# Value products of the second unit in blocks of four chunks, and one key chunk moved out of the prologue

## What was changed

The second unit of a pair no longer multiplies two chunks in each of its four stages; it multiplies chunks 0 to 3 in stage 0, 4 to 7 in stage 2 and none in stages 1 and 3. The second key chunk of a pair is projected in the pair's own first stage instead of in the last stage of the pair before, for the first pair instead of in the prologue. The extras, exponentials, masks and the other steps of VectorE get other places, and scores of even chunks wait in every pair for the copy of their keys.

```diff
--- before.py
+++ after.py
@@ -32,7 +32,6 @@
 RUN = 512
 RUNS = B * S // RUN
 SLOW = 1024
-EARLY = 4
 MASKED = -1.0e30
 LOWEST = -3.0e38
 EPS = 1e-5
@@ -47,10 +46,11 @@
 
 
 
-
-EXTRA = {(0, 0): (("V", 0, 3), ("K", 0, 2)), (0, 1): (("X", 0, 0), ("K", 0, 3)),
-         (1, 0): (("V", 1, 0),), (1, 1): (("X", 1, 0), ("V", 1, 1)), (1, 2): (("K", 1, 0),),
-         (1, 3): (("V", 1, 2), ("K", 1, 1))}
+PRODUCTS = (((0, 1), (2, 3), (4, 5), (6, 7)), ((0, 1, 2, 3), (), (4, 5, 6, 7), ()))
+EXTRA = {(0, 0): (('V', 0, 3), ('X', 0, 0), ('K', 0, 1), ('K', 0, 2)),
+         (0, 1): (('K', 0, 3),),
+         (1, 1): (('X', 1, 0), ('V', 1, 0), ('V', 1, 1)),
+         (1, 3): (('K', 1, 0), ('V', 1, 2))}
 
 
 
@@ -66,11 +66,17 @@
 
 
 
-EXPS = (((2, 2, 0), (1, 1, 0), (1,), (1,)), ((2, 0), (1, 1, 0), (2, 0), (2, 0, 0)))
+EXPS = (((3, 0, 1, 0, 0), (2, 0), (1,), (1,)),
+        ((2,), (1, 2, 0, 0), (2,), (1, 0, 0)))
 
 LAST_EXPS = (((0, 2, 2), (2,), (2,), (0,)), ((0, 0), (0,), (0,), (0,)))
 
-KEEPS = {4: (0, 1), 5: (2,), 6: (3,)}
+
+LATE_KEEPS = ({0: (4, 5, 6), 2: (7,)}, {0: (4, 5), 1: (6,), 4: (7,)})
+KEEPS = ({2: (0, 1), 3: (2,), 4: (3,)}, {5: (0, 1), 6: (2,), 7: (3,)})
+SETTLE = (2, 4)
+SUM = (4, 4)
+PIECE_AT = (0, 2)
 
 
 def use_there(g, use):
@@ -99,7 +105,7 @@
 ORDER = pair_uses(0)
 USES = len(ORDER)
 assert USES % 3 == 0
-PROLOGUE = [("K", 1, 0), ("N", 0, 0), ("N", 0, 1), ("Q", 0, 0), ("K", 1, 1)]
+PROLOGUE = [("K", 1, 0), ("N", 0, 0), ("N", 0, 1), ("Q", 0, 0)]
 INDEX = {}
 for _use in PROLOGUE:
     INDEX[(-1, _use)] = len(INDEX)
@@ -657,29 +663,27 @@
             w = window(g, h)
             if unit_there(g, h, 1):
                 largest(1 - h)
-            if unit_there(g, h, 2):
-                for e in (EARLY, EARLY + 1):
-                    keep(w - 2, h, e)
             for c in range(STEPS):
-                if c == 2 and unit_there(g, h, 2):
-                    for e in range(EARLY + 2, 8):
+                if c == PIECE_AT[h] and piece_there_now(g):
+                    if h == 0:
+                        scale_piece(g)
+                    else:
+                        round_piece()
+                if unit_there(g, h, 2):
+                    for e in LATE_KEEPS[h].get(c, ()):
                         keep(w - 2, h, e)
-                    inverse(w - 2, h)
                 if c == 2 and isinstance(g, int) and g == PAIRS - 1:
                     if h == 0:
                         statistics_first()
                     else:
                         rows_first()
                 if unit_there(g, h, 1):
-                    if c == 4:
+                    if c == SETTLE[h]:
                         settle(1 - h)
-                    for e in KEEPS.get(c, ()):
+                    for e in KEEPS[h].get(c, ()):
                         keep(w - 1, 1 - h, e)
-                if c == 3 and piece_there_now(g):
-                    if h == 0:
-                        scale_piece(g)
-                    else:
-                        round_piece()
+                if unit_there(g, h, 2) and c == SUM[h]:
+                    inverse(w - 2, h)
                 if there(g, ("S", h, c)):
                     group_tops(g, h, c)
 
@@ -958,8 +962,10 @@
                     use = ("S", h, s)
                     if there(g, use):
                         begin(g, use)
-                        if isinstance(g, int) and g == 0 and h == 0 and s in (4, 6):
-                            pe.wait_ge(ring_free, at(g, ("K", 0, s // 2)) + 1)
+                        if h == 0 and s % 2 == 0:
+
+                            of, before = (g, 0) if ("K", 0, s // 2) in ORDER else (g - 1, 1)
+                            pe.wait_ge(ring_free, at(of, ("K", before, s // 2)) + 1)
                         score(g, h, s, slot_of(g, use), with_mask).then_inc(ring_full, 1)
                 for s in both:
                     use = ("T", h, s)
@@ -970,7 +976,7 @@
                         pe.sem_inc(turn_begun, 1)
                         turn(c, slot_of(g, use)).then_inc(ring_full, 1)
                 if unit_there(g, h, 2):
-                    for c in (2 * stage, 2 * stage + 1):
+                    for c in PRODUCTS[h][stage]:
                         pe.wait_ge(ring_free, turned_use(g, h, c) + 1)
                         multiply(h, c).then_inc(pv_done, 1)
                 for use in extras_at(g, h, stage):
```

## What the kernel has to compute

```python
q = (layernorm(x) @ Wq) * inv_temp          # 16 heads of 64
k, v = ctx @ Wk, ctx @ Wv                   # 4096 keys for each of 4 batches
scores = einsum('bhtd,bhsd->bhts', q, k) / sqrt(64)
full_attn = softmax(where(mask, scores, -inf))
threshold = top_k(scores, 32)[0][..., -1:]
sparse = full_attn * (scores >= threshold)
attn = sparse / (sum(sparse) + 1e-8)
x = x + einsum('bhts,bhsd->bhtd', attn, v) @ Wo
# then self-attention with 256 queries, and a gated FFN on blockwise 4-bit values
```

## Where the time went without the edit

| | |
|---|---|
| time, median of 3 runs (lowest, highest) | 2563.05 us (2554.91, 2563.2) |
| time of the profiled execution | 2560.07 us |
| its span | 2558.3 us |
| granted clock, mean of the span | 0.983 |
| PE busy | 2479.4 us (97%) |
| PEld (weight loads) busy | 1839.6 us (72%) |
| DVE busy | 2102.9 us (82%) |
| ACT busy | 2089.5 us (82%) |
| PE value product, line 903 | 8192 matmuls, 503.8 us |
| PE key projection, line 838 | 2048 matmuls, 467.0 us, of it idle before: 8.8 us for the context's DMA |
| ACT copy of `pt` from the ring, line 701 | 512, mean 1051 ns |
| DVE mask (`keep`), line 578 | 512, mean 1292 ns |
| ACT exponential, line 732 | 512, mean 1169 ns |

### Its profile

One profiled execution on the slowest core, in us unless ns is written; L12 is line 12 of the kernel. 1 busy time (PEld: TensorE's weight loads), 2 busy tenths in 40 slices (PEclk: granted clock), 3 DMA queues, 4 the chain that ended last, 5 costly groups with the idle time before them and its releaser, 6 DMA issues. The chain is left out here.

```text
span 2558.3 us, 81279 instructions
## 1 busy us (share of the span) xinstructions
PE 2479.4 (97%) x31574; PEld 1839.6 (72%) x31574; DVE 2102.9 (82%) x7982; ACT 2089.5 (82%) x3232; POOL 129.2 (5%) x274
## 2 busy tenths in 40 slices
PE   6999999999999999999999999999999999988987
PEld 4777777777777777777777777777777777766654
DVE  6888888888888888888888888888888888844776
ACT  5888888888888888888888898888888888857872
POOL 0000000000000000000000000000000000020000
PEclk9999999999999999999999999999999999989898
DMA  4000000021000000030000001120000000110000
GB/s 109 16 18 20 20 19 12 22 67 35 20 19 20 19 18 20 24 86 13 17 18 18 20 20 24 39 63 20 20 20 14 16 19 15 41 40 1 3 5 11
DMA packets 92869, 65.30 MB, mean 26 GB/s; under 512 B 54800, under 2 KB 82992, under 8 KB 92208
## 3 DMA queue, kind: packets, MB, share of 16 engines
q1 hardware_dynamic: 92336, 58.49, 9.9%
HBM read 54.16 MB, written 3.51 MB: 23 GB/s over the span
## 5 line engine op out<-in xcount | busy, mean ns | idle before, releaser
L534 DVE MAX8 cand<-scores 128x8 f32<-128x128 f32 x4096 | 830.0, 277 | 123.2 <-issue 123.1
L578 DVE SCALAR_TENSOR_TENSOR probs<-scores,top,probs 128x1024 f32<-128x1024 f32 x512 | 646.9, 1292 | 139.4 <-POOLq L409 75.1
L732 ACT ACTIVATE probs<-scores,neg_max 128x1024 f32<-128x1024 f32 x512 | 591.8, 1169 | 1.8 <-DVE neg_max L554 1.8
L903 PE MATMUL o_acc<-pt,values 128*64 128x128 f32 x8192 | 503.8, 276 | 0.5 <-issue 0.5
L701 ACT ACTIVATE scores<-ring 128x1024 f32<-128x1024 f32 x512 | 503.5, 1028 | 0.0
L701 ACT ACTIVATE pt<-ring 128x1024 f32<-128x1024 f32 x512 | 501.8, 1051 | 0.9 <-PE ring L895 0.9
L847 PE MATMUL ring<-wv_x,ctx_sb 64*128 64x128 f32 x8192 | 489.8, 275 | 0.1
L880 PE MATMUL ring<-keys,q_x 64*128 64x512 f32 x2048 | 488.7, 596 | 0.0
L847 PEld LDWEIGHTS ring<-wv_x,ctx_sb 64*128 64x128 f32 x8192 | 471.8, 188 | 18.1 <-issue 15.9
L838 PE MATMUL ring<-ctx_sb,wk_x 64*128 64x512 f32 x2048 | 467.0, 595 | 8.8 <-DMA ctx_sb<-ctx_t 8.8
L903 PEld LDWEIGHTS o_acc<-pt,values 128*64 128x64 f32 x8192 | 442.0, 137 | 17.9 <-issue 0.7
(11 more groups left out here) (194 smaller groups left out, 1602.8 us busy)
## 6 DMA issues: line engine op xcount, KB each, us to landing
ctx_sb<-ctx_t SPq DMA_DIRECT2D x64, 256.0 KB, 5.0
wk_x<-w_pack SPq DMA_DIRECT2D x128, 64.0 KB, 2.6
wq_x<-w_pack SPq DMA_DIRECT2D x128, 64.0 KB, 2.5
wv_x<-w_pack SPq DMA_DIRECT2D x128, 64.0 KB, 2.3
wo_x<-w_out SPq DMA_DIRECT2D x32, 128.0 KB, 2.0
w_rounded<-xq_first SPq DMA_DIRECT2D x30, 80.0 KB, 1.6
weights<-w_rounded SPq DMA_DIRECT2D x1, 2240.0 KB, 8.6
x_sb<-x SPq DMA_DIRECT2D x1, 1024.0 KB, 6.3
```

Of the source, the lines that this page charges most:

```text
L534: last = dve.max(cand[:, h, head, 8 * k:8 * k + 8], scores[:, h, head, k * GRP:(k + 1) * GRP])
L578: dve.scalar_tensor_tensor(out=probs[:, head, chunk], in0=scores[:, par, head, chunk], scalar=top[:, par, head, TOPK - 1:TOPK], in1=probs[ ...
L732: act.activation(probs[:, head, chunk], scores[:, par, head, chunk], ACT.Exp, bias=neg_max[:, par, head:head + 1], scale=float(D) ** -0.5, ...
L903: ins = pe.matmul(o_acc[par][cols, 0:P], values[:, c * (CH // P) + k, cols], pt[:, c % 4, head * CH + k * P:head * CH + (k + 1) * P], star ...
```

## Measured

Change in run time: +1.1%.

The change made the kernel slower: 2586.54 us (median of 4, 2584.92 to 2593.53) against 2562.28 us (2554.91 to 2563.2). The ratio is 1.011, with a 95% interval of 1.0094 to 1.0127. The profiled execution took 2593.53 us, the longest of the four, and its span is 2591.7 us, so the two traces lie 33.4 us apart where the medians lie 24.3 us apart.

A forecast was written before the change was run, and what follows sets the result against it. TensorE was taken to bound the kernel: 64 fewer product blocks save 11 to 18 us, likeliest 14, the prologue 0 to 2 us, and moved VectorE and ScalarE work costs nothing, giving 2549 us, between 2538 and 2564.

The forecast's parts named there:

- the change leaves all of it there: the same matmuls, the same copies, only in another order: Attention stretch: only TensorE's own work counts, and reordering leaves it unchanged; only the cost of changing the array's split can go.
- the shorter prologue: Start of the kernel: without the key chunk the first scores start earlier, but other uses wait behind the same transfers; 0 to 2 us.
- A product block less: Second unit's value products: each block fewer saves 0.17 to 0.28 us; 64 blocks save 11 to 18 us, likeliest 14.
- The further 0.11 us for leaving the product: Key chunk behind a product: 3.54 us against 3.43 us behind another 64*128 block, counted in the upper saving per block.
- The rival that I named: Second unit's product stages: ScalarE one `pt` copy late in both, 67 us lost against 14 gained; slower by over 0.5%: 0.11.
- my count of copies there: Second unit's product stages: by count of copies and exponentials, ScalarE just keeps up, so no new wait for `pt`.

## Review

### Why the prediction was wrong

The forecast was 2549 us, from the statement that TensorE does the same work in another order, that its waits come to a few microseconds, and that 64 fewer product blocks save 11 to 18 us. Measured were 2586.54 us against 2562.28 us.

**The step that failed** is "the change leaves all of it there: the same matmuls, the same copies, only in another order". The work is the same, but the old order had no idle moment over 1970 us and the new one has 15.9 us. The order was what kept TensorE fed, and I priced it at nothing.

**Main cause 1, the loop's jump, 12 to 15 us.** The move of the key chunk left a value chunk, 128 short matmuls and loads, as the last block before TensorE's loop jumps back. In every pass the next transposes then stopped after 10 matmuls, for 0.42 us on average beyond their usual time, and in each a fetch of instructions had moved 2.2 to 2.9 us ahead of their restart. The branch was issued 1.0 us ahead of the block behind it, where the kernel before, with a key chunk last, issued it 3.5 us ahead. With TensorE's loop written out, in the same order of work, the kernel took 2571.4 us, 15 us less. With only the key chunk moved, in the kernel before, the gap appeared there too, and the time rose from 2558.2 to 2580.5 us. The Trainium skill says, in "Runtime: NRT & Kernel Launch", section "Instruction fetch mechanics", that a taken branch to a place outside the fetched window has to fetch it by DMA before execution goes on. By that rule the traces agree, with the addition that the kernel before paid nothing for the same jump, since its fetch ran under a key chunk of 3.43 us.

**Main cause 2, the start and the end, 13 to 16 us.** I expected the shorter prologue to give 0 to 2 us. Instead the first query projection came 3.65 us later (59.55 against 55.90 us), and by the second pair the work was some 11.5 us behind. The traces of the other kernels divide this roughly. With the key chunk moved alone, in the kernel before, the second pair's query projection starts 3.8 us late. With the key chunk put back into its old place, and all the rest of the change kept, it starts 5.1 us late with a value chunk of 3.6 us still to do, so 8.7 us behind: the wait for the first top-32 search doubled from 3.65 to 7.22 us there, because a value chunk no longer stood ahead of it, and the first transposes waited 2.7 us more. In the kernel with its loop written out a pair takes 69.61 us, less than the 69.70 us of before, and yet that kernel is 13 us slower than before (ratio 1.0049): what is left there lies outside the steady pairs. From the last query projection to the last output projection the changed kernel loses another 4 us or so, and the one with its loop written out only 1.5 us; why is open. The pieces add up to more than 24.3 us because they are read from an execution 7 us longer than its median, and because the kernel before measured 2558.2 us beside the written-out loop and 2562.3 us beside the change.

**The saving was mis-sized and spent again.** A product block less was to save 0.17 to 0.28 us. The four-chunk product measured 3.64 us against 2 x 1.90 us: 0.16 us per block saved, so some 10 us over all pairs where 14 us were forecast. The further 0.11 us for leaving the product was not gained in the one place where transposes run directly into a key chunk: that chunk took 3.54 us too, though a short wait of 0.18 us stood ahead of it. The Trainium skill states, in "TensorEngine Tiling (Array Packing)", section "Key Properties", that changing the tiling mode drains the engine. The trace agrees in kind: weight loads stood idle for 0.17 us behind a 128*64 block. The saving of 0.30 us per pair went into two waits: 0.25 us in the second stage, most likely for a mask, and 0.26 us, in the last stage, around a copy of the scores that the product used to cover. With the grouping alone, in the kernel before, such waits came to 1.2 us per pair, and the kernel took 2589.8 us. A product block fills no ring buffer, so where it is taken away TensorE meets the ring before ScalarE has emptied it. The new places of the extras, exponentials and masks win most of that back: with the whole change but the key chunk's move a pair takes 69.81 us, against 70.63 us with the grouping alone and 69.70 us before.

**The rival that I named did not happen.** I gave 2616 us for the case that the second unit's products wait for the copy of `pt` which ScalarE has just begun. The four-chunk product ran without a gap in both stages; my count of copies there held. The direction was missed because I counted only that one dependence, and not the blocks that now followed each other with no product between.

### What to carry to other kernels

Where one engine is busy without a gap, each block of it also covers something: a copy that frees a buffer, a mask, a first search, the fetch of the loop's next instructions. Before taking a block away or moving it, list what ends under it, at the loop's jump and in the first pass as well as in the steady one. Here a block of few, long instructions had to stand last in the loop, and the first block of the next pass must not depend on it: with a key chunk there but the next scores reading its keys, the time rose by 30 us. Where the trace holds the loop's branch instruction, read how far ahead of the next block it was issued.

### What was unexpected in the hardware

- The branch of TensorE's loop was issued 3.5 us ahead of the work behind it where a key chunk (32 instructions in 3.43 us) stood last, and 1.0 us ahead where a value chunk (128 in 3.57 us) did: by estimate some 36 instructions in both cases.
- The instruction packet moved 1.0 to 1.7 us behind the branch, and TensorE went on 2.2 to 2.9 us behind the packet, in the two kernels read for it; the profile calls the gap "issue".
- With the key chunk moved alone, TensorE ran 8 score matmuls and 10 transposes behind the jump and then stopped, behind all 28 jumps at the same place; the changed kernel stops there too.
- The kernel with the key chunk put back fetched no instructions on q8 from 1000 to 2000 us, while the kernel before fetched nine packets of 16 KB per pair, with 81374 and 81279 instructions executed in all. What decides it is open.
